# Feed-forward of the last layer: eighteen rounding passes shared by VectorE, ScalarE and GpSimd

## What was changed

Before, VectorE did the grid pass of unit 0, all six clamps and five off passes (all but unit 2); ScalarE did five grid passes and the off pass of unit 2. After, GpSimd does the grid and clamp of unit 5 and then the grid of unit 4; ScalarE does the grids of units 1, 2 and 3 and the off passes of units 2 and 5; VectorE keeps the grid of unit 0, five clamps and four off passes. The waits of TensorE, VectorE and ScalarE are set to the new owners. The arithmetic is the same.

```diff
                 for c in range(CH):
                     half = c // 2
-                    pe.wait_ge(hq_dve, (2, 5)[half])
-                    pe.wait_ge(hq_act, 1)
+                    pe.wait_ge(hq_dve, (2, 4)[half])
+                    pe.wait_ge(hq_act, (1, 2)[half])
...
-                for m in range(1, 5):
+                for m in range(1, 4):
                     hidden_grid(m)
                 act.wait_ge(h_grid, 3)
                 nc.scalar.activation(placed(2), place(2), ACT.Copy, bias=-MAGIC).then_inc(hq_act, 1)
-                hidden_grid(5)
+                act.wait_ge(hidden_pool, len(ON_POOL) + 2)
+                nc.scalar.activation(placed(5), place(5), ACT.Copy, bias=-MAGIC).then_inc(hq_act, 1)
...
                 def clamp_hidden(m):
                     if m == 0:
                         dve.wait_ge(on_grid, 3)
+                    elif m == 4:
+                        dve.wait_ge(hidden_pool, len(ON_POOL) + 3)
                     else:
                         dve.wait_ge(act_grid, 2 + m)
...
-                for m in range(UNITS_H):
+                for m in range(UNITS_H - 1):
                     clamp_hidden(m)
                     if m != 2:
                         off_grid(m)
...
+                pool.wait_ge(h_chain, 3)
+
+                def hidden_grid(m):
+                    p = height[m % FT]
+                    nc.gpsimd.tensor_scalar(place(m), place(m), h_inv[0:p, 0:1], MAGIC, ALU.mult, ALU.add).then_inc(hidden_pool, 1)
+                hidden_grid(5)
+                pool.wait_ge(hidden_pool, len(ON_POOL) + 1)
+                nc.gpsimd.tensor_scalar(place(5), place(5), MAGIC + QMAX, MAGIC - QMAX - 1.0, ALU.min,
+                                        ALU.max).then_inc(hidden_pool, 1)
+                hidden_grid(4)
                 for c in range(2):
                     four = slice(4 * c, 4 * c + 4)
                     pool.wait_ge(y3_read, c + 1)
```

## The program it belongs to

```python
def _act_fake_quant(x, clip_factor):
    scale = jax.nn.sigmoid(clip_factor) * jnp.max(jnp.abs(x)) / QMAX
    return jnp.clip(_ste_round(x / scale), -QMAX - 1.0, QMAX) * scale
...
xq = _act_fake_quant(x, clip_x[0])
gate = jnp.einsum('bsh,ih->bsi', xq, _weight_fake_quant(w_gate))
up = jnp.einsum('bsh,ih->bsi', xq, _weight_fake_quant(w_up))
h = _act_fake_quant(jax.nn.silu(gate) * up, clip_down[0])
return jnp.einsum('bsi,hi->bsh', h, _weight_fake_quant(w_down))
```

## Where the time went without the edit

| what | us |
|---|---|
| median of 3 executions (557.38 to 558.57) | 557.64 |
| the profiled execution, its own time | 557.26 |
| its span in the trace | 555.5 |
| VectorE busy over the span | 474.6 (85%) |
| GpSimd busy over the span | 336.0 (60%) |
| `h_inv` written, first pass starts (us from the span's start) | 539.51 |
| from there to the span's end | 16.0 |

### One profiled run, no edit

One profiled execution on the slowest core, in us unless ns is written; L12 is line 12 of the kernel. 1 busy time (PEld: TensorE's weight loads), 2 busy tenths in 40 slices (PEclk: granted clock), 3 DMA queues, 4 the chain that ended last, 5 costly groups with the idle time before them and its releaser, 6 DMA issues. The chain is left out here.

```text
span 555.5 us, 15413 instructions
## 1 busy us (share of the span) xinstructions
PE 495.9 (89%) x5610; PEld 319.5 (58%) x5610; DVE 474.6 (85%) x1142; ACT 409.1 (74%) x895; POOL 336.0 (60%) x407
## 2 busy tenths in 40 slices
PE   3998999999999997998897999999979999999523
PEld 0456888888888876888772455555423333334202
DVE  3898999999999997648867999998888999997687
ACT  4898999999999995567664555555548888887842
POOL 2686888888888888656641888888644111113212
PEclk9999999999999999899998999999969999999876
DMA  9100000000113110000003510000000000000002
GB/s 208 61 3 3 6 7 8 3 14 7 41 41 86 34 46 17 2 0 2 1 1 42 58 21 18 17 18 19 15 7 14 12 5 3 2 2 4 0 0 76
DMA packets 13840, 12.85 MB, mean 23 GB/s; under 512 B 5116, under 2 KB 11271, under 8 KB 13671
## 3 DMA queue, kind: packets, MB, share of 16 engines
q1 hardware_dynamic: 13766, 11.88, 9.3%
HBM read 7.55 MB, written 1.05 MB: 15 GB/s over the span
## 5 line engine op out<-in xcount | busy, mean ns | idle before, releaser
L517 POOL TENSOR_TENSOR p_lo<-p,p_hi 128x512 f16<-128x512 f32 x123 | 142.2, 1157 | 24.8 <-ACT p L419 20.9
L1586 ACT ACTIVATE arena_v<-wide 128x512 f32<-128x512 f32 x128 | 76.3, 599 | 16.1 <-PE wide L1408 13.4
L1782 DVE TENSOR_REDUCE neg_max<-wide 128x2 f32<-128x512 f32 x128 | 84.1, 684 | 3.0 <-PE wide L1388 1.4
L417 ACT ACTIVATE p_hi<-wide 128x512 f16<-128x512 f32 x128 | 76.5, 598 | 11.2 <-PE wide L350 7.6
L1542 ACT ACTIVATE arena_v<-wide 128x256 f32<-128x256 f32 x128 | 49.2, 384 | 46.5 <-PE wide L1320 23.4
L534 DVE TENSOR_REDUCE neg_max<-wide 128x4 f16<-128x1024 f32 x64 | 78.3, 1224 | 4.7 <-PE wide L328 0.3
L419 ACT ACTIVATE p<-wide 128x512 f32<-128x512 f32 x128 | 77.1, 602 | 0.0
L1711 DVE SCALAR_TENSOR_TENSOR arena_o<-arena_v,gate,wide 128x256 f32<-128x256 f32 x128 | 58.2, 477 | 8.4 <-ACT arena_v L1542 5.9
L369 PE MATMUL wide<-arena_v,p_hi 128*128 128x65 f16 x512 | 54.6, 195 | 3.3 <-POOL p_lo L517 3.3
L373 PE MATMUL wide<-arena_v,p_lo 128*128 128x65 f16 x512 | 54.5, 194 | 0.0
L371 PE MATMUL wide<-arena_v,p_hi 128*128 128x64 f16 x512 | 54.4, 193 | 0.0
(11 more groups left out here) (327 smaller groups left out, 1378.3 us busy)
## 6 DMA issues: line engine op xcount, KB each, us to landing
shift_rows<-neg_max_t SPq DMA_DIRECT2D x128, 0.5 KB
arena_v<-in_f_w SPq DMA_DIRECT2D x8, 256.0 KB, 2.9
arena_o<-ctx_halves SPq DMA_DIRECT2D x12, 128.0 KB
arena_v<-arena_o SPq DMA_DIRECT2D x96, 16.0 KB
out<-xres SPq DMA_DIRECT2D x4, 256.0 KB, 2.4
arena_o<-in_ctx_t SPq DMA_DIRECT2D x1, 768.0 KB, 6.0
xres<-in_x SPq DMA_DIRECT2D x1, 768.0 KB, 10.3
arena_v<-in_ctx_tok SPq DMA_DIRECT2D x4, 192.0 KB, 2.8
```

Source lines behind the costliest of these rows:

```text
L417: nc.scalar.activation(p_hi[:, s % RING, cols], score_bank[s % 2][:, cols], ACT.Exp, scale=SCALE0)
L517: nc.gpsimd.tensor_tensor(p_lo[:, s % RING, cols], p32[:, s % 2, cols], p_hi[:, s % RING, cols], ALU.subtract).then_inc(lo_ready, 1)
L1586: nc.scalar.activation(p1[:, s % RING1, :], score_bank[s % 2][:, :], ACT.Exp, scale=SCALE1).then_inc(p1_ready, 1)
L1782: nc.vector.tensor_reduce(neg_max1[:, g, QT * j:QT * j + QT], max_home(s)[:, :].rearrange("p (q k) -> p q k", q=QT), AX.X, ALU.max, negate ...
```

## On the chip

Change in run time: +0.28%.

The changed kernel takes 559.23 us, median of 13 executions, against 557.66 us for the kernel before. The ratio is 1.0028, 95% interval 1.0018 to 1.0039: 1.6 us slower. (One execution at 635.52 us, with a mean granted clock of 0.739 where the others have 0.945 to 0.962, is in the median but not in the ratio; the median of the other twelve is 559.06.)

The account below looks back on a forecast made before the run. VectorE was taken as the whole chain of waits up to the last addition. Its remaining 6.9 us plus GpSimd's 3.3 us in turn end about 549.7 instead of 547.8, moving the end 1.1 to 2.1 us, to 559.2 us (range 556.8 to 560.9).

Parts of the forecast that it names:

- The direction: Whole kernel: slower, likeliest 559.2 us; chance 0.68 slower by over 0.2%, 0.24 within 0.2%, 0.08 faster by over 0.2%.
- the mechanism: Rounding stage: VectorE's back-to-back rounding passes and GpSimd's three run one after the other, 6.9 us and 3.3 us.
- the 1.6 us of the forecast: End of the kernel: forecast to move later by 1.1 to 2.1 us, to about 559.2 us.
- That the two engines exclude each other: Rounding stage: VectorE's and GpSimd's passes block each other's SBUF access, read from GpSimd's addition taking 1.04 us, not 0.69.
- GpSimd's undisturbed time: GpSimd's three moved 1024-column passes: rather 1.1 us each, 3.3 us in all, ending near 543 if undisturbed.
- The price of the collision: Rounding stage: VectorE's 6.9 us and GpSimd's 3.3 us in turn, to about 549.7 instead of 547.8.
- The gain without a collision: Side by side, GpSimd done by 543: VectorE freed of 1.3 us, time falls 0.8 us to 556.8 us.
- How GpSimd's turn falls: Rounding stage: GpSimd early, first 24 matmuls start up to 3 us late; GpSimd starved, the clamp of unit 4 waits.
- give back 0.3 us only: Down product: TensorE's second 24 matmuls, starting at 547.88, could start at 547.56, only 0.32 us earlier.
- clear 0.2%: Whole kernel: the forecast's threshold for a change in time; slower by over 0.2% was given 0.68.

## Review

### Why the prediction was right, and where it was not

The prediction was 559.2 us, between 556.8 and 560.9, more likely slower; measured were 559.23 us and a ratio of 1.0028 (1.0018 to 1.0039). The direction and the mechanism held. That the figure agrees is in part luck: the changed stage and what follows it cost 0.95 us and not the 1.6 us of the forecast, and the other 0.6 us came from ahead of it.

**The main cause.** VectorE's rounding passes and GpSimd's hold each other up when they run side by side. Three of VectorE's passes went from 0.69 us to 1.50, 1.40 and 1.42, 2.25 us together, and the clamp that releases the first half of the down product ended 6.36 us after the first rounding pass instead of 4.14. With GpSimd's passes cut to eight columns and everything else kept, VectorE's were at 0.69 again, and the stretch from the first rounding pass to the end fell from 16.94 to 14.64 us (15.99 in the kernel before). With three passes that nobody waits for added to the kernel before, it rose to 18.13 us. So the redistribution by itself brings 1.35 us (15.99 to 14.64), and the collision takes 2.30 (14.64 to 16.94): net 0.95 us lost.

VectorE's rounding passes account for all of it. Its last off pass ends 8.31 us after the first rounding pass in the kernel before, 6.99 with eight-column GpSimd passes and 9.22 in the changed kernel: 1.32 us gained by two passes fewer, 2.23 lost to the collision. In all eight traces of this study the span ends 7.6 to 7.8 us after that pass, whichever clock the down product had.

**That the two engines exclude each other was read from one row, and it held.** In the kernel before, VectorE's last addition took 1.04 us beside GpSimd's, against 0.69 for the one before. The Trainium skill (SBUF — State Buffer, "Who interferes with whom") has it that VectorE instructions in a two-port mode, `tensor_scalar` among them, contend with GpSimd for one pair of ports, while a reduction does not. The traces agree: with three GpSimd passes added to the kernel before, ahead of the rounding stage and beside VectorE's reductions, they took 1.04 to 1.12 us, the reductions stayed at 1.22 us and a product from PSUM at 1.28 us, and the kernel took 557.99 us, ratio 1.0002 (0.9992 to 1.0011). A VectorE instruction as fast as a rounding pass that keeps off those ports was not tried, so that it is the ports, and not VectorE's rate, is not shown by these runs alone; that the passes take turns is shown by their times, given below under the price.

**GpSimd's undisturbed time was right.** Three passes at 1.1 us, 3.3 us in all, were estimated from narrow passes; beside reductions they took 1.12, 1.04 and 1.12 us, 3.28 in all.

**The price of the collision was sized too high.** The forecast laid all 3.3 us of GpSimd's passes end to end with VectorE's, so that VectorE's last off pass would end 10.2 us after the first rounding pass. It ended at 9.22: VectorE lost 2.25 us to GpSimd passes that take 3.28 us alone, 0.71 to 0.81 us for each. The times fit passes that take turns and hand over a little early. Each of the three long VectorE passes ends 0.55 us after the GpSimd pass that it waited for (543.70 and 544.25, 545.13 and 545.68, 547.19 and 547.74), where alone it takes 0.69. Each GpSimd pass ends 0.88 to 0.99 us after the VectorE pass that it waited for, where alone it takes 1.04 to 1.12. So 0.13 to 0.22 us of each pass do not have to wait, and the forecast took the whole pass for blocked. The Trainium skill (SBUF — State Buffer, "Who interferes with whom") says that the loser fully blocks; the trace agrees, but for that part at each hand-over. With one GpSimd pass given back to ScalarE, VectorE lost 1.51 us to two, so the price goes by the pass.

**The gain without a collision was sized too low.** Of the 1.3 us that two passes fewer free, the forecast let only 0.8 us reach the end, because TensorE could start its second half only 0.3 us earlier. With GpSimd's passes cut to eight columns the end came 1.35 us earlier: all of the gain arrived. The last addition came only 0.47 us earlier (12.04 us after the first pass, against 12.51), but that comparison mixes clock levels: with the second 24 matmuls at the lower level (2.74 us instead of 1.66) the kernel before's last addition came at 13.36, and its end at 15.92 us all the same. The forecast ended at the last addition and left the stores out. In the profile of the kernel before GpSimd's second addition meets VectorE's and ends at 551.47, so that the store of chunk 1, which SyncE issues before those of chunks 2 and 3, is issued at 551.49 and the other two at 551.88 and 552.37, right behind it; the span ends 3.1 us after the last of them. With narrow GpSimd passes the last store was alone, issued at 552.43, and the end followed 2.57 us later.

**How GpSimd's turn falls.** The prediction left open whether GpSimd would slip in early or be starved. It slipped in: its three passes alternate with VectorE's (the third lets one more of VectorE's by), all are over by 547.19, and the first matmul starts 7.56 us after the first rounding pass instead of 5.33. The clamp of unit 4 does not wait for it.

**What TensorE did.** It was forecast to give back 0.3 us only. In the changed kernel it becomes what VectorE waits for (0.49 and 0.59 us), since all 48 matmuls run at 0.50 of full speed after 8.04 us without work. That moves the last addition and not the end: with TensorE kept busy by 24 matmuls that nobody reads the 48 took 3.07 us instead of 5.28, the last addition came 0.92 us earlier, and the end stayed at 16.97 us and the kernel at 559.14 us.

**What is not the change.** 1.57 us were measured and 0.95 are in the rounding stage and behind it. The profiled execution lost 2.45 us more ahead of that stage, with 0.66 of full clock from 400 to 425 us instead of 0.80, in instructions that are the same in both kernels. The same program, measured in a second set of executions, took 557.50 us against 557.60, ratio 1.0000 (0.9986 to 1.0014), though its stage from the first rounding pass took 16.95 us again. The low clock comes with and without the change. In eight profiled executions, whose instructions ahead of the rounding stage are the same, the four with 0.80 in that stretch start the first rounding pass at 538.15 to 540.36, the four with 0.66 at 540.47 to 542.33; of the changed kernel's two, one is in each group, and the kernel before with three more GpSimd passes in the rounding stage is among the four with 0.66. The cost of about 0.95 us, 0.17%, is shown by two traces of the changed kernel (16.94 and 16.95 us) against two of the kernel before's stage (15.99 and 15.92); that whole executions stand 0.28% above the kernel before was not found again, and how a low clock ahead of the stage is shared out among executions stays open. On that measure the slowdown may be too small to clear 0.2%.

### What to carry to other kernels

An idle engine beside a busy one is not free time: in this kernel VectorE's `tensor_scalar` passes over float32 in SBUF and GpSimd's took turns, about 0.75 us of VectorE for each GpSimd pass, more than the 0.69 us that a pass taken from VectorE frees. So put GpSimd's share, where the order of the work allows it, beside VectorE's reductions or its reads of PSUM, or give it to ScalarE if that has room: its grid passes take 1.13 to 1.15 us in both kernels, so the collision did not touch them. Before moving work, look in the trace for one VectorE instruction of the same shape that is longer beside GpSimd than alone. For an effect of 1 us in 560, read the stage's own length from a fixed start in two or more traces; ahead of it two executions of one program differed by 3.8 us. And follow the chain to the last store: a last addition 0.9 us earlier changed nothing at the end.

### What the runs showed that I had not expected

- A GpSimd pass over eight columns took 0.56, 0.82 and 1.24 us beside VectorE's rounding passes, and cost VectorE nothing that the trace shows (0.68 or 0.69 us for every clamp and off pass).
- A pass of VectorE lost 0.71 to 0.81 us to a GpSimd pass of 1.04 to 1.12 us, in five traces with three full passes or two, to within 0.01 us each time.
- The last stores set the end together: the last addition came 0.92 us earlier with TensorE at full clock and the end did not move, with the store of chunk 1 issued at 555.23 us and three stores leaving within 0.9 us.
- The span ended 7.6 to 7.8 us after VectorE's last off pass in all eight traces, with the down product in 3.07 us or in 5.46. Why the two ways to the end, TensorE slow or the additions and stores crowded, cost the same is open.
- The same program in two sets of executions, each beside the kernel before, came out at ratios of 1.0028 (1.0018 to 1.0039) and 1.0000 (0.9986 to 1.0014): the intervals don't overlap, so they hold less than the difference between one set of executions and another.
